# A decoder on one core: the convolution's eight-term sums split between VectorE and GpSimd, and six PSUM banks in place of four

**Profile.** The page is one execution under the profiler, slowest core; times in us unless marked ns, Lnnn a source line. Parts: engine busy times, 40 slices in busy tenths (PEclk is TensorE's granted clock), DMA queues, the critical chain, the costliest instruction groups (busy, mean ns, idle before and its releaser), DMA issues.

```text
span 571.7 us, 10376 instructions
## 1 busy us (share of the span) xinstructions
PE 471.6 (82%) x3178; PEld 359.4 (63%) x3178; DVE 318.8 (56%) x1031; ACT 154.0 (27%) x397; POOL 313.8 (55%) x369
## 2 busy tenths in 40 slices
PE   3999989984959999999979999999578767667291
PEld 1656744454628889888978767577346656556181
DVE  4549679978803343434333478877784534435162
ACT  5332040003304334333332311256142322222000
POOL 7995730022067777777776515644006777777141
PEclk9999899987879999999998999999779999998597
DMA  8990010171466889888886294001164886674791
GB/s 290 354 384 27 1 55 0 32 250 57 109 192 184 259 257 254 264 239 275 261 269 211 87 292 152 0 1 54 29 167 137 258 248 194 221 210 128 225 351 49
DMA packets 61047, 100.46 MB, mean 176 GB/s; under 512 B 9968, under 2 KB 41680, under 8 KB 60880
## 3 DMA queue, kind: packets, MB, share of 16 engines
q1 hardware_dynamic: 50512, 71.42, 40.7%
q0 software_dynamic: 10496, 28.56, 16.4%
HBM read 75.49 MB, written 24.46 MB: 175 GB/s over the span
## 4 chain that ended last, share of the span: by engine, by line
PE 42%; DVE 17%; POOL 13%; issue 10%; DMA 9%; SPq 3%; ACT 3%; DVEq 0%; POOLq 0%; ACTq 0%
PE bank L1100 10%; PE bank L1108 9%; POOL e_y_rows L1059 6%; POOL arena L1053 5%; DMA arena<-e_y_rows 4%; DVE arena L679 3%; DVE acc L670 3%; PE bank L324 3%; SPq L1205 3%; PE bank L1089 3%; DMA arena<-token_rows,arena 3%; DMA e_y_rows<-arena 2%; PE bank L1488 2%; POOL arena L596 2%; PE bank L1030 2%
## 5 line engine op out<-in xcount | busy, mean ns | idle before, releaser
L1053 POOL DMA_INDIRECT arena<-token_rows,arena x104 | 101.0, 971 | 86.3 <-issue 29.9
L1059 POOL DMA_INDIRECT e_y_rows<-arena x104 | 102.8, 989 | 36.0 <-issue 28.5
L1100 PE MATMUL bank<-arena 128*88 128x128 f32 (+1 forms) x832 | 112.8, 279 | 0.4 <-ACT arena L1132 0.3
L1100 PEld LDWEIGHTS bank<-arena 128*88 128x88 f32 (+1 forms) x832 | 100.6, 164 | 1.3 <-ACT arena L1132 1.1
L1108 PE MATMUL bank<-arena 88*128 88x256 f32 (+1 forms) x336 | 92.5, 389 | 3.2 <-DVE arena L1183 3.0
L1132 ACT ACTIVATE arena<-bank 128x256 f32<-128x256 f32 x104 | 39.9, 384 | 133.6 <-PE bank L1089 133.4
L1089 PE MATMUL bank<-ident,arena 128*128 128x128 f32 x208 | 42.3, 288 | 33.7 <-DMA arena<-token_rows,arena 33.5
L1182 DVE TENSOR_TENSOR arena<-arena 128x1 int32<-128x1 f32 x104 | 16.8, 162 | 93.6 <-PE bank L1108 74.9
L1108 PEld LDWEIGHTS bank<-arena 88*128 88x128 f32 (+1 forms) x336 | 57.1, 195 | 7.6 <-issue 3.2
L1089 PEld LDWEIGHTS bank<-ident,arena 128*128 128x128 f32 x208 | 28.9, 148 | 49.2 <-DMA arena<-token_rows,arena 21.7
L204 POOL TENSOR_SCALAR veps<-mv 128x1 f32<-128x1 f32 x36 | 12.7, 352 | 83.1 <-DVE mv L199 82.8
(11 more groups left out here) (236 smaller groups left out, 745.4 us busy)
## 6 DMA issues: line engine op xcount, KB each, us to landing
arena<-in_up_dram SPq DMA_DIRECT2D x32, 352.0 KB
arena<-in_down_dram SPq DMA_DIRECT2D x32, 352.0 KB
e_y_rows<-acc SPq DMA_DIRECT2D x7, 1024.0 KB, 10.3
arena<-e_y_rows SPq DMA_DIRECT2D x8, 896.0 KB, 11.1
arena<-e_y_rows SPq DMA_DIRECT2D x8, 768.0 KB, 10.1
arena<-in_up_dram SPq DMA_DIRECT2D x16, 384.0 KB, 3.5
arena<-in_down_dram SPq DMA_DIRECT2D x16, 192.0 KB, 3.7
arena<-in_filters_dram SPq DMA_DIRECT2D x1, 2048.0 KB, 12.4
```

Of the source, the lines that this page charges most:

```text
L1053: pool.indirect_dma_start(out=m.xg[:, x % m.span, :], out_offset=None, in_=rows, in_offset=bass.IndirectOffsetOnAxis(ap=m.list[:, x:x + 1] ...
L1059: pool.indirect_dma_start(out=m.y_rows, out_offset=bass.IndirectOffsetOnAxis(ap=m.home[:, x % SLOTS:x % SLOTS + 1], axis=0), in_=m.y[:, x ...
L1100: mm = pe.matmul(bank[2 + x % 2][0:m.im, i * P:(i + 1) * P], m.ring_up[:, x % SLOTS, c0:c0 + m.im], m.xgT[:, x % 2, d, :], start=(d == 0), ...
```

**Timings so far.**

| what | value |
|---|---|
| measured, median of 3 | 571.11 us |
| the profiled execution's own time | 573.61 us |
| its span in the profile | 571.7 us |
| PE busy, share of the span | 471.6 us (82%) |
| DVE busy | 318.8 us (56%) |
| POOL busy | 313.8 us (55%) |
| granted TensorE clock, 115 to 120 us | 1.00 |
| granted TensorE clock, 120 to 125 us | 0.66 |
| POOL busy between 90 and 120 us | 0.00 us |

**Task.**

```python
def _L0_xattn_ref(k, v, q, ssm_kernel, D, head_dim):   # head_dim = 8, H = 16
    ...
    kv = jnp.einsum('bhil,bhjl->bijhl', k_, v_)
    kv_f = jnp.fft.rfft(kv, n=fft_size)
    kernel_f = jnp.fft.rfft(ssm_kernel, n=fft_size)
    y = jnp.fft.irfft(kv_f * kernel_f, n=fft_size)[..., :L]
    out = y + kv * D[None, None, None, :, None]
    out = jnp.einsum('bijhl,bhil->bjhl', out, q_)          # the sum over 8 values of i
    ...
x = _layernorm(x + _L0_xattn_ref(ctx_2048, ctx_2048, x, L0_xattn_ssm_kernel, L0_xattn_D, 8), axis=-1)
```

**Patch.** Units 2, 6, 10, ... 30 (each of them a d = 0) are summed by GpSimd, in three additions that halve the number of terms; VectorE sums the other 24. TensorE uses six banks in turn, so unit u waits until unit u-6 has been read. TensorE and the transfers that waited for the last fold now wait for GpSimd's eight folds too. GpSimd's subtraction for `sg_l`, which it did first in this stage, comes after its fold of unit 18. Two semaphores of the first stage become one.

```diff
-            act.wait_ge(slopes_negated, 1)
+            act.wait_ge(slopes_parity_set, 1)
...
+        pool_folded = sem("pool_folded")
+        POOL_FOLDS = range(2, 2 * H, 4)
...
-            if u >= 4:
-                pe.wait_ge(queried, u - 3)
+            if u >= 6:
+                pe.wait_ge(queried, u - 5)
             if d:
-                pe.matmul(bank[u % 4][:, :], toep[:, h, P:2 * P], products(h)[:, 0, :], start=True, stop=False)
-            pe.matmul(bank[u % 4][:, :], toep[:, h, 0:P], products(h)[:, d, :], start=not d, stop=True).then_inc(convolved, 1)
+                pe.matmul(bank[u % 6][:, :], toep[:, h, P:2 * P], products(h)[:, 0, :], start=True, stop=False)
+            pe.matmul(bank[u % 6][:, :], toep[:, h, 0:P], products(h)[:, d, :], start=not d, stop=True).then_inc(convolved, 1)
...
             pe.wait_ge(head_done, H)
+            pe.wait_ge(pool_folded, len(POOL_FOLDS))
...
                     dve.wait_ge(convolved, u + 1)
-                    dve.tensor_tensor(pr[:, u % 4, :, :, :], bank[u % 4][:, :].rearrange("p (b j i) -> p b j i", b=B, j=CJ),
+                    if u >= 4:
+                        dve.wait_ge(queried, u - 1)
+                        if u in POOL_FOLDS:
+                            dve.wait_ge(pool_folded, u // 4)
+                    dve.tensor_tensor(pr[:, u % 4, :, :, :], bank[u % 6][:, :].rearrange("p (b j i) -> p b j i", b=B, j=CJ),
                                       qc[d][:, :, None, h * CJ:(h + 1) * CJ].broadcast_to([P, B, CJ, CJ]),
                                       ALU.mult).then_inc(queried, 1)
-                if u:
+                if u and u - 1 not in POOL_FOLDS:
                     fold(u - 1)
...
-            pool.wait_ge(weights_high, 2)
-            pool.tensor_tensor(sg_l[:, :, :], sg_f[:, :, :], sg_h[:, :, :], ALU.subtract).then_inc(weights_low, 1)
+            for u in POOL_FOLDS:
+                h, d = ORDER[u // 2], u % 2
+                pool.wait_ge(queried, u + 1)
+                terms = pr[:, u % 4, :, :, :]
+                for n in (4, 2):
+                    chain.link(pool.tensor_tensor(terms[:, :, :, 0:n], terms[:, :, :, 0:n], terms[:, :, :, n:2 * n], ALU.add))
+                pool.tensor_tensor(convT[:, d, :, h * CJ:(h + 1) * CJ], terms[:, :, :, 0], terms[:, :, :, 1], ALU.add
+                                   ).then_inc(pool_folded, 1)
+                if u == 18:
+                    pool.wait_ge(weights_high, 2)
+                    pool.tensor_tensor(sg_l[:, :, :], sg_f[:, :, :], sg_h[:, :, :], ALU.subtract).then_inc(weights_low, 1)
...
             sp.wait_ge(head_done, H)
+            sp.wait_ge(pool_folded, len(POOL_FOLDS))
```

More of the change, by code:

```diff
@@ L141, in build_program @@
         weights_low = sem("weights_low")
-        slopes_negated = sem("slopes_negated")
-        parity_set = sem("parity_set")
+        slopes_parity_set = sem("slopes_parity_set")
         ones_set = sem("ones_set")
@@ L429, in stage1_act @@
         def stage1_act(act):
-            act.wait_ge(slopes_negated, 1)
+            act.wait_ge(slopes_parity_set, 1)
             for h in range(H):
                 act.activation(decay[:, h, :], diff[:, :], ACT.Exp, scale=nslope[:, h:h + 1]).then_inc(decay_done, 1)
-            act.wait_ge(parity_set, 2)
+            act.wait_ge(slopes_parity_set, 3)
             act.wait_ge(pads_zeroed, 1)
@@ L473, in stage1_dve @@
             dve.wait_ge(masks_in, 64)
[L474 to L477, removed]
+            dve.tensor_scalar(nslope[:, :], slope[:, :], -1.0, None, ALU.mult).then_inc(slopes_parity_set, 1)
+            dve.tensor_scalar(parity[:, 0:1], parity[:, 1:2], 1.0, None, ALU.add).then_inc(slopes_parity_set, 1)
+            dve.wait_ge(slopes_parity_set, 2)
+            dve.tensor_scalar(parity[:, 1:2], parity[:, 1:2], -1.0, None, ALU.mult).then_inc(slopes_parity_set, 1)
             for c in range(2):
```

**Effect.** The kernel now needs 0.6% less time.

The changed kernel takes 569.38 us (median of 20 executions, 566.37 to 573.14) where the kernel before, run beside it, takes 572.81 us (20 executions, 570.99 to 576.18). The ratio is 0.994 with a 95% interval of 0.9925 to 0.9954: 3.4 us faster, between 2.6 and 4.3. The profiled execution's own time is 569.71 us, its span 567.8 us.

The account below looks back on a forecast made before the run. VectorE, having started behind, closes the convolution stage; after the change slightly slower TensorE limits it. Gains of 2.7 us (products end earlier) and 0.6 us (shorter tail) give 571.1 - 3.3 = 567.8 us; predicted 567.7 us, range 564.8 to 570.8.

Parts of the forecast that it names:

- The prediction's sum: Whole kernel: convT's turn starts 3.3 us earlier and what follows moves along, 571.1 - 3.3 = 567.8 us.
- its starting point: Whole kernel before the change: 571.1 us, from which the forecast subtracts 3.3 us.
- VectorE closes the stage before: Convolution: VectorE needs 2.4 us per head, TensorE 2.58, but VectorE ends last because it started behind.
- VectorE loses 4.8 us of folds: Convolution: eight folds of about 0.60 us leave VectorE, about 4.8 us; TensorE cannot follow that far.
- With six banks unit 4 starts when the transposes end: TensorE in the convolution: starts at 79.63, 28 units take 36.1 us, ending about 115.7 instead of 118.38: 2.7 us.
- VectorE then waits for each bank: Convolution: VectorE, now faster by a head's margin, waits for each bank; no separate size given.
- One multiply and one fold behind the last product: Convolution's end, before convT's turn: about 1.5 us instead of 2.15, another 0.6 us gained.
- GpSimd's fold takes some 1.7 us: Convolution: 1.1 us of additions, some 1.7 with starts and waits; last ends near 117, about level with VectorE's.
- the strongest way to the other side: GpSimd's strided additions take 5 us, unit 30's fold delays the turn: 571.2 us or more; no separate chance given.
- A smaller fall of the clock behind the stage: Around convT's turn: shorter idling before it might spare part of the clock's fall to 0.66; counted as nothing.

Follow-up runs that it names:

- banks alone: Changed kernel with six banks kept and all 32 folds back on VectorE; ratio 1.0019 (0.9996 to 1.0043) against the kernel before.
- folds alone: Changed kernel with GpSimd's eight folds kept but four banks as before; ratio 0.9973 (0.9948 to 0.9998) against the kernel before, 1.5 us faster.

**Why the prediction was right.**

The main cause: the stage's end passed from VectorE to TensorE, and the stage became 36.83 us instead of 40.18, 3.35 us shorter, in both profiles of the changed kernel; the measured gain is 3.4 us (2.6 to 4.3). The prediction's sum was 3.3 us. The forecast of 567.7 us is 1.7 us below the measured 569.38, as far as its starting point, 571.11 us from three runs, is below the 572.81 us measured beside the changed kernel. That the sum meets the gain to a tenth of a microsecond is partly luck: it left out a term of 0.5 to 1.0 us (the last point), and the interval of the gain is 1.7 us wide. Point by point:

- *VectorE closes the stage before, though TensorE is the slower engine per head (2.58 us against 2.4), because it started behind.* Right that it closes it: with six banks and all folds left on VectorE, TensorE ended its products 2.6 us sooner, waited 4.73 us for VectorE, and the stage stayed at 40.17 us (ratio 1.0019, 0.9996 to 1.0043). The reason is incomplete. After its first four heads VectorE also does 1.87 us of early routing, which the prediction does not name. The timeline of before (line 700 begins the routing, 706 ends it, 679 is the next multiply, 614 TensorE's next product):

```profile
90.55 0.17 DVE L700 MEMSET onesh<- 128x128 f16 x1
...
92.19 0.20 DVE L706 TENSOR_SCALAR arena<-iota 128x64 f32<-128x64 f32 x1
92.42 0.69 DVE L679 TENSOR_TENSOR arena<-bank,xTl 128x512 f32<-128x512 f32 x1
93.25 1.10 PE L614 MATMUL bank<-arena 128*128 128x512 f32 x2 [0.66 <-DVE arena L679]
```

From the first multiply on, sixteen heads of 2.38 us and the routing make 40.0 of VectorE's 40.18 us. TensorE starts 0.84 us behind that multiply, and with 36.2 us for its fourteen heads and 1.5 us to the turn it needs 38.5 us. Without the routing VectorE's 38.1 us would not be the longer (an estimate). The sum did not suffer, since it began at the measured end of the stage and from there followed TensorE alone.
- *VectorE loses 4.8 us of folds, and TensorE lets only part of that through.* Right. With fifteen folds on GpSimd instead of eight the stage took the same 36.83 us. With a third of TensorE's products left out it took 35.56 us, bound by VectorE. By these two, eight folds leave VectorE 1.27 us of margin, about two folds of 0.60 us, so some six would do (an estimate).
- *With six banks unit 4 starts when the transposes end, and 28 units take 36.1 us.* Right: no idle time behind the transposes, 81.39 to 117.60, 36.2 us.
- *VectorE then waits for each bank.* Only near the end. It had four units in store and was busy for 35.61 of the 36.83 us; the first idle time that its trace shows in front of a bank came at 113.35 us. The sum did not hang on it: VectorE only has to be waiting when the last products come.
- *One multiply and one fold behind the last product, 1.5 us instead of 2.15.* Right, 1.50 us.
- *GpSimd's fold takes some 1.7 us and its last is about level with VectorE's.* It takes 1.58 us and ended 0.45 us earlier, so the strongest way to the other side, additions of 5 us on GpSimd, did not come near. VectorE does the same fold at 0.60 us a piece: GpSimd is 2.6 times slower, and the work cost nothing there, since GpSimd had nothing to do between 90 and 120 us before. The Trainium skill, "GPSIMD Engine Reference", section "4.1 Engine selection", gives elementwise sums to VectorE, with GpSimd about two times slower where an operation has two inputs. The trace agrees on the direction; its 2.6 compares three two-input additions with one reduction, so it does not test that ratio. It shows that an engine on no chain may still be the better place. The Trainium skill, on the same page, section "1. Specifications", says that GpSimd shares its SBUF interfaces with VectorE, with contention where VectorE reads two SBUF inputs or runs in a two-port mode. Here one of the multiply's inputs lies in PSUM and the fold has one input, and the trace shows no slowing of VectorE: 682 to 684 ns for a multiply and 676 ns for a fold in the changed kernel, 682 and 676 before.
- *A smaller fall of the clock behind the stage, counted as nothing.* This term was too small: it was worth 0.5 to 1.0 us. TensorE idled 1.50 us ahead of the turn instead of 2.15, and the granted clock there was 1.00 in both profiles instead of 0.66. From the turn's start to the products that build the expert lists took 31.09 and 31.55 us, against 32.04 in the one profile of before. With six banks alone, where TensorE idled 4.73 us, the clock was 0.50 and it took 33.13 us. The measured times cannot show 0.5 to 1.0 us apart from the stage's 3.35: their interval is wider, and the rest of the program, 400.4 to 403.6 us from the first expert's tokens to the end in the profiles of before, changed, banks alone, folds alone and fifteen folds, scatters by more. The two together, 3.8 to 4.3 us, lie at the upper end of the measured 2.6 to 4.3.

What each half is worth: banks alone nothing, folds alone 1.5 us by time (0.1 to 3.0; ratio 0.9973, 0.9948 to 0.9998), together 3.4. The folds alone have a stage of 40.3 and 40.2 us in two profiles, because the clock fell when TensorE came out of a wait of 1.56 us, which cost 1.7 and 1.6 us. So in the profiles the banks, added to the folds, shorten the stage by 3.5 and 3.4 us, and about half of that is the clock. What the folds alone show of a gain in these profiles lies behind the stage, where the idling of 1.50 us left the clock at 1.00 and the way to the expert lists took 31.54 and 31.09 us. Whether the wait also costs the clock in every execution that was not profiled, and why it did not in the profile of before, which has the same wait, stays open.

**What to carry to other kernels.**

Where two engines run a pipeline nearly level, compare their time per item, not which one ends the chain: the one that ends it may only have started late or have other work in between (here 1.87 us of routing), and the gain of relieving it stops at the other's rate (here 4.8 us taken off, 3.35 us gained). More buffers and less work can each be worth little alone and more together; measure the stage between two marks of its own, since what lies ahead of it moved by up to 2.6 us from one execution to the next. Work moved to a slower engine cost nothing here, because that engine's last piece ended before the other's.

**What the runs showed of the hardware.**

A wait of TensorE of only 1.56 us was followed by its lower clock in both profiles of the folds alone (a product's two halves in 1.79 and 2.04 us instead of 1.02), and not in the profile of before, after a wait of the same length at the same place. Ahead of the turn a wait of 1.50 us (1.51 in one) left the clock at 1.00 in all five profiles that had it, and waits of 2.15, 4.73 and 6.08 us were followed by 0.66, 0.50 and 0.59 in the 5 us around or behind them. The time up to the first multiply varied between 80.4 and 83.0 us among executions that run the same first stage.
